# A fused block of layer norm, RWKV attention and feed-forward: a reordered opening

### What does this kernel compute?

```python
mod = (_silu(c) @ wmod).reshape(8, 6, 1, -1)          # c: 8x512, wmod: 512x3072
sa, ca, ga, sb, cb, gb = (mod[:, i] for i in range(6))
ga = (2 * (ga >= 0) - 1) * jnp.maximum(jnp.abs(ga), 0.25)   # gb likewise
h = _layernorm(x) * (1 + ca) + sa                     # x: 8x1024x512
x = x + ga * attn(h)
h = _layernorm(x) * (1 + cb) + sb
x = x + gb * ffn(h)

def attn(x):                                          # on batches of 256 tokens
    xx = pad(x)[:, :-1]                               # the token before
    xk = x * time_mix_k + xx * (1.0 - time_mix_k)     # xv, xr likewise
    k, v = xk @ Wk.T, xv @ Wv.T
    sr = sigmoid(xr @ Wr.T)
    return (sr * _wkv(-exp(time_decay), time_first, k, v)) @ Wo.T
```

### What does the change do?

Loads: the scale half of the first modulation weights comes right behind `c`, then the first x tile, the shift half, the five channel rows, the second x tile, `Wk`, `Wv`, `Wr`, the two gate weights and last `Wo` (before: channel rows, `Wk`, `Wv`, x, both modulation halves, `Wr`, `Wo`, second x, gate weights). The modulation products come before all weight transposes. The transposes of `Wk`, `Wv` and `Wr` use two banks for chunks 0 and 1 and for chunks 2 and 3 a bank that belongs to that weight's projection, and VectorE makes the leading part of chunks 2 and 3 of `Wk` and `Wv` itself. The transposes of `Wo` move behind the gate products into the first step, through `misc`, and ScalarE evicts them all. In step 0 alone the shifted part of the r mix is added by VectorE (`add_shifted`), without ScalarE's product and without the DMA, and the counts of the semaphores are shifted accordingly.

```diff
+        LOW_ORDER = ((MK, 2), (MK, 0), (MK, 3), (MK, 1), (MV, 2), (MV, 0),
+                     (MV, 3), (MV, 1), (MR, 0), (MR, 1), (MR, 2), (MR, 3))
+        def wt_bank(m, c):
+            return proj[2][:, c] if c < 2 else (proj[0], proj[1], proj[2])[m][:, c - 2]
...
             sp.dma_start(c_in, io["c"]).then_inc(c_loaded, 16)
+            sp.dma_start(wmod1[:, :, C:2 * C], wmod_rows[:, :, C:2 * C]).then_inc(wmod1_loaded[SCALE1], 16)
+            load_x(0, 0)
+            sp.dma_start(wmod1[:, :, 0:C], wmod_rows[:, :, 0:C]).then_inc(wmod1_loaded[SHIFT1], 16)
             for i, name in enumerate(("mix_k", "mix_v", "mix_r", "decay", "first")):
...
             load_x(0, 1)
-            sp.dma_start(wmod_ga, wmod_rows[:, :, 2 * C:3 * C]).then_inc(wmod_ga_loaded, 16)
+            load_weights(MK, "Wk")
+            load_weights(MV, "Wv")
+            load_weights(MR, "Wr")
+            sp.dma_start(wmod_ga[:], wmod_rows[:, :, 2 * C:3 * C]).then_inc(wmod_ga_loaded, 16)
             sp.dma_start(wmod_gb[:], wmod_rows[:, :, 5 * C:6 * C]).then_inc(wmod_gb_loaded, 16)
+            load_weights(MO, "Wo")
...
-            add_shifted_products(0)
...
+            def gates_copied(g):
+                act.wait_ge(gates_in_psum, 2)
+                nc.scalar.activation(gate_abs[:, g], misc[0:B, g], ACT.Copy).then_inc(gates_taken, 1)
+            def output_weights(c):
+                act.wait_ge(wo_in_psum, c + 1)
+                nc.scalar.activation(per["wT"][:, MO - SPLIT, c, :], misc[:, c % 2], ACT.Copy).then_inc(wo_ready, 1)
...
-            transposed_weights(0)
-            transposed_weights(1)
-            rstd_of(0)
-            normalise(0, 0)
             act.wait_ge(mod_rows_in_psum, 1)
             nc.scalar.activation(mod_rows[:, 0], proj[1][0:B, 0], ACT.Copy).then_inc(mod_rows_ready, 1)
-            modulate(0, 0, range(CT), True)
-            mixprods(0, 0, range(CT), False)
-            transposed_weights(2)
-            mix_leading(0, 0)
+            act.wait_ge(eps_ready, 4)
+            rstd_of(0)
+            normalise(0, 0)
...
+            for c in range(CT):
+                modulate(0, 0, (c,), True)
+                mixprods(0, 0, (c,), False)
+                if c == 1:
+                    transposed_weights(0, range(0, 1))
+            transposed_weights(0, range(1, 2))
+            mix_leading(0, 0, after_first=False)
+            transposed_weights(1, range(0, 1))
+            rstd_of(1)
             mixprods(0, 1, range(CT), False)
-            transposed_weights(3)
-            mix_leading(0, 1)
-            act.wait_ge(const_ready, 3)
-            shifted_products(0, False)
-            rstd_of(1)
-            mix_leading(0, 2, True)
+            transposed_weights(1, range(1, 2))
+            mix_leading(0, 1, after_first=False)
             normalise(1, 1)
+            mixprods(0, 2, range(CT), False)
+            transposed_weights(2, range(0, 2))
+            mix_leading(0, 2, after_first=False)
             state_weights(0, 0)
+            transposed_weights(2, range(2, CT))
             output_weight(0, 0, 0, False)
...
                     if not last:
                         rstd_of(s + 2)
+                        if not behind:
+                            for g in range(2):
+                                gates_copied(g)
+                            output_weights(0)
+                            output_weights(1)
...
                     inverse(u + 1, 1)
+                    if not behind:
+                        output_weights(2)
+                        output_weights(3)
...
-            transpose_weights(MK)
-            transpose_weights(MV)
             pe.wait_ge(silu_step, 3)
-            pe.wait_ge(wmod1_loaded, 16)
+            pe.wait_ge(wmod1_loaded[SCALE1], 16)
             modulation(proj[1][0:B, SCALE1], wmod1, 1).then_inc(mod_rows_in_psum, 1)
+            pe.wait_ge(wmod1_loaded[SHIFT1], 16)
             modulation(proj[1][0:B, SHIFT1], wmod1, 0).then_inc(mod_rows_in_psum, 1)
...
-            transposes(0, 0, range(2, CT), False)
-            transpose_weights(MR)
-            transpose_weights(MO)
-            pe.wait_ge(wt_lo_ready, 12)
             transposes(0, 0, range(0, 2), False)
+            transpose_weights(MK, range(0, 2))
+            transposes(0, 0, range(2, 3), False)
+            transpose_weights(MK, range(2, 3))
+            transposes(0, 0, range(3, 4), False)
+            transpose_weights(MK, range(3, 4))
+            transpose_weights(MV)
+            pe.wait_ge(wt_lo_ready, 4)
             project(0, 0, 0, 0, range(0, 1), False)
-            pe.wait_ge(mod1_ready, 2)
+            transpose_weights(MR, range(0, 2))
+            pe.wait_ge(wt_lo_ready, 8)
             project(0, 0, 0, 0, range(1, 2), False)
-            pe.wait_ge(wt_even, 2)
-            pe.wait_ge(wt_odd, 2)
-            pe.wait_ge(hT_ready, 4)
+            transpose_weights(MR, range(2, 4))
             transposes(1, 1, range(0, 2), False)
             project(0, 0, 1, 1, range(0, 1), True)
             transposes(1, 1, range(2, 4), False)
+            pe.wait_ge(wt_lo_ready, 12)
             project(0, 0, 0, 0, range(2, 3), False)
...
                     else:
-                        gates()
+                        for g in range(2):
+                            gates(g)
+                        transpose_output_weights(range(0, 2))
                     if ahead:
                         project(s + 1, 1 - h, 0, u + 2, range(0, 1), True)
                     if behind:
                         out_project(s - 1, b - 1 + h, 1 - h, range(2, 4), ahead)
+                    else:
+                        transpose_output_weights(range(2, 4))
...
+            def low_weights(m, cs, both=False):
+                for c in cs:
+                    if both:
+                        dve.wait_ge(wt_in_psum, 4 * m + c + 1)
+                        nc.vector.tensor_copy(per["wT_hi"][:, m, c, :], wt_bank(m, c)).then_inc(wt_hi_copied, 1)
+                        dve.wait_ge(wt_hi_copied, 2 * m + c - 1)
+                    else:
+                        dve.wait_ge(wt_hi_ready, min(2 * m, 4) + c + 1)
+                    nc.vector.tensor_tensor(per["wT_lo"][:, m, c, :], wt_bank(m, c), per["wT_hi"][:, m, c, :],
+                                            ALU.subtract).then_inc(wt_lo_ready, 1)
...
-            transposed_weights(0)
-            transposed_weights(1)
             stats(0, 0, 16, range(TT_), False)
...
+            stats(1, 1, 16, range(0, 1), True)
...
+            low_weights(0, range(2, 3), both=True)
+            add_shifted(0, 0, range(0, 2))
+            low_weights(0, range(0, 1))
+            low_weights(0, range(3, 4), both=True)
+            add_shifted(0, 0, range(2, 4))
+            low_weights(0, range(1, 2))
+            mix_rest(0, 0, (0, 2))
+            low_weights(1, range(2, 3), both=True)
+            low_weights(1, range(0, 1))
+            low_weights(1, range(3, 4), both=True)
+            add_shifted(0, 1, range(CT))
             neg_mean_rstd(1, True)
+            low_weights(1, range(1, 2))
+            mix_rest(0, 1, (0, 2))
             state_start(0, 0, 0)
             running_max(0, 0)
...
+            add_shifted(0, 2, range(CT))
+            low_weights(2, range(0, 2))
+            mix_rest(0, 2, (0, 2))
+            low_weights(2, range(2, 4))
```

More of the change, by code:

```diff
@@ L167, in xT_bank @@
             return (misc[:, (k + 1) % 2], up[k % 2], down[k % 2], down[k % 2])[c]
+        LOW_ORDER = ((MK, 2), (MK, 0), (MK, 3), (MK, 1), (MV, 2), (MV, 0),
+                     (MV, 3), (MV, 1), (MR, 0), (MR, 1), (MR, 2), (MR, 3))
+        def wt_bank(m, c):
+            return proj[2][:, c] if c < 2 else (proj[0], proj[1], proj[2])[m][:, c - 2]
         c_in = gate[0:B, :]
         chan_rows = state_bufs[0:5 * CT, 0, 0, 0:P]
-        w_raw = [t[:].rearrange("p a b c -> p (a b) c") for t in (gw, num, kp_er)] + [yT[:, 0]]
+        w_raw = [t[:].rearrange("p a b c -> p (a b) c") for t in (gw, num)] + [yT[:, 0], yT[:, 1]]
         wmod1 = whole[:, 0:2].rearrange("p m c t -> p (m c t)").rearrange("p (k n) -> p k n", k=CT)
-        wmod_ga = yT[:, 1]
         wmod_gb = xres
@@ L178, in network @@
         pair1 = state[:, 1].rearrange("p a i t -> p (a i t)")
+        wmod_ga = y_first
         silu_exp, silu_den, silu_rec = (
@@ L191, in network @@
         w_loaded = [sem(f"w_loaded{m}") for m in range(4)]
-        wmod1_loaded = sem("wmod1_loaded")
+        wmod1_loaded = [sem("wmod1_scale_loaded"), sem("wmod1_shift_loaded")]
         wmod_ga_loaded = sem("wmod_ga_loaded")
@@ L217, in network @@
         wt_hi_ready = sem("wt_hi_ready")
+        wt_hi_copied = sem("wt_hi_copied")
         wt_lo_ready = sem("wt_lo_ready")
-        wt_even = sem("wt_even")
-        wt_odd = sem("wt_odd")
+        wo_in_psum = sem("wo_in_psum")
+        wo_ready = sem("wo_ready")
         x_loaded = [sem("x_loaded0"), sem("x_loaded1")]
@@ L372, in residual, with load_weights @@
```

(175 more changed lines are left out.)

13 lines of the change are left out of this document (2 added, 11 removed).

### Where does the old version spend its time?

The page is one execution under the profiler, slowest core; times in us unless marked ns, Lnnn a source line. Parts: engine busy times, 40 slices in busy tenths (PEclk is TensorE's granted clock), DMA queues, the critical chain, the costliest instruction groups (busy, mean ns, idle before and its releaser), DMA issues.

```text
span 1548.4 us, 18688 instructions
## 1 busy us (share of the span) xinstructions
PE 1494.2 (96%) x6189; PEld 1136.6 (73%) x6189; DVE 1281.5 (83%) x1761; ACT 969.0 (63%) x1345; POOL 116.6 (8%) x118
## 2 busy tenths in 40 slices
PE   5789999999999999999999799999999999999997
PEld 3657776677766777667785478888888888888885
DVE  3699999999999999999976987777777777777777
ACT  4798899888899888998856633333333333333331
POOL 0011111110111101111010000000000000000011
PEclk9899999999999999999989999999999999999999
DMA  7133564445644456444736300000000000000044
GB/s 299 48 62 99 113 143 82 110 111 112 142 85 110 109 110 142 89 106 82 217 63 151 52 14 28 28 27 27 28 27 27 21 20 27 27 27 20 21 86 78
DMA packets 64757, 122.72 MB, mean 79 GB/s; under 512 B 5540, under 2 KB 21944, under 8 KB 64464
## 3 DMA queue, kind: packets, MB, share of 16 engines
q0 software_dynamic: 23488, 52.44, 20.4%
q1 hardware_dynamic: 41232, 69.81, 13.1%
HBM read 68.72 MB, written 37.78 MB: 69 GB/s over the span
## 4 chain that ended last, share of the span: by engine, by line
PE 89%; DVE 5%; ACT 4%; issue 1%; DMA 1%; SPq 0%; DVEq 0%; ACTq 0%; POOLq 0%
PE misc L1005 13%; PE proj L982 10%; PE proj L983 10%; PE proj L984 10%; PE proj L857 6%; PE proj L859 6%; PE proj L858 6%; PE proj L927 4%; PE proj L929 4%; PE proj L928 4%; PE misc L929 4%; PE misc L928 4%; PE misc L927 4%; PE misc L962 2%; DMA whole<-in_wmod 1%
## 5 line engine op out<-in xcount | busy, mean ns | idle before, releaser
L982 PE MATMUL proj<-mix_hi,wT_hi 128*128 128x512 f32 x768 | 316.5, 412 | 4.6 <-DVE mix_lo L1364 4.6
L983 PE MATMUL proj<-mix_lo,wT_hi 128*128 128x512 f32 x768 | 301.5, 393 | 0.0
L984 PE MATMUL proj<-mix_hi,wT_lo 128*128 128x512 f32 x768 | 301.5, 393 | 0.0
L593 ACT ACTIVATE hq<-hq 128x512 f32<-128x512 f32 x128 | 80.6, 630 | 282.6 <-DVE hq L1254 147.5
L1005 PE MATMUL misc<-wT,yT 128*128 128x512 f32 x512 | 226.6, 596 | 2.5 <-DVE xres L1438 2.5
L1005 PEld LDWEIGHTS misc<-wT,yT 128*128 128x128 f32 x512 | 97.4, 191 | 114.1 <-issue 111.8
L857 PE MATMUL proj<-xq_hi,w1q_hi 128*128 128x512 f32 x448 | 175.8, 392 | 3.4 <-DVE xq_lo L1233 1.8
L982 PEld LDWEIGHTS proj<-mix_hi,wT_hi 128*128 128x128 f32 x768 | 146.1, 190 | 41.1 <-DVE mix_lo L1364 8.5
L859 PE MATMUL proj<-xq_hi,w1q_lo 128*128 128x512 f32 x448 | 174.3, 389 | 0.0
L983 PEld LDWEIGHTS proj<-mix_lo,wT_hi 128*128 128x128 f32 x768 | 146.2, 190 | 34.9 <-issue 6.4
L984 PEld LDWEIGHTS proj<-mix_hi,wT_lo 128*128 128x128 f32 x768 | 145.6, 190 | 31.1
(11 more groups left out here) (184 smaller groups left out, 2877.1 us busy)
## 6 DMA issues: line engine op xcount, KB each, us to landing
xin<-in_x SPq DMA_DIRECT2D x16, 1024.0 KB, 5.2
num<-state POOLq DMA_DIRECT2D x32, 512.0 KB, 5.4
whole<-y_first POOLq DMA_DIRECT2D x30, 512.0 KB, 4.6
out<-xres POOLq DMA_DIRECT2D x30, 512.0 KB, 5.6
w1q<-in_w SPq DMA_DIRECT2D x32, 256.0 KB, 2.9
w2raw<-in_w SPq DMA_DIRECT2D x16, 512.0 KB, 3.4
y_rest<-out SPq DMA_DIRECT2D x3, 1024.0 KB, 5.6
whole<-in_wmod SPq DMA_DIRECT2D x1, 2048.0 KB, 14.2
```

Source lines behind the costliest of these rows:

```text
L982: nc.tensor.matmul(proj[m][:, i], hi, mix_hi[:, m, c], start=(c == 0), stop=False)
L983: nc.tensor.matmul(proj[m][:, i], hi, mix_lo[:, m, c], start=False, stop=False)
L984: last = nc.tensor.matmul(proj[m][:, i], lo, mix_hi[:, m, c], start=False, stop=(c == CT - 1))
```

### What were the times without the change?

| what | us |
|---|---|
| median of 3 runs | 1548.67 (1544.14 to 1550.02) |
| the profiled execution, its own time | 1550.17 |
| its span in the trace | 1548.4 |
| TensorE matmul busy in the span | 1494.2 (96%) |
| VectorE busy | 1281.5 (83%) |
| ScalarE busy | 969.0 (63%) |
| TensorE's share of the chain that ended last | 89% |

### Faster or slower?

The changed kernel took 1532.18 us (median of 4 runs, 1530.27 to 1533.61), the kernel before, run beside it, 1547.91 us: 15.73 us less, a ratio of 0.99 with a 95% interval of 0.9877 to 0.9924. The profiled execution has a span of 1531.8 us, against 1548.4 before.

What follows compares the result with a forecast made beforehand. The prediction took TensorE as never idle for long from about 110 us, with a chain of other engines deciding the opening before its last gap; 11 + 4 - 3 = 12 us saved gave 1536.5 us, range 1527 to 1545.

Steps and rivals of the forecast that it cites:

- the end of TensorE's last gap in the opening: Mark at 107.28 us before, where a projection waits for mix_lo; the opening is worth only the time this comes earlier.
- Modulation products earlier, 11 us: Opening loads: second half of modulation weights near 12 us, products done near 17 instead of 27.80 us, about 11 us saved.
- 4 us more up to the first scan: Before the denominators' first scan: VectorE adding shifted products instead of a 4.76 us DMA, plus own transpose banks, may give 4 us.
- VectorE's four added copies: Before the first scan: copies on VectorE that lose some of what the DMA's removal and own banks give; no separate size.
- About 3.5 us, taken as 3 in the sum: ScalarE before TensorE is full: two gate copies and four output-weight evictions, 594 ns each, give back about 3.5 us.
- The way to slower: Between first and second step: output weights' transposes wait mutually, delaying second-step projections, ending at 1553 us; slower by over 0.5%: 0.05.

### Why was the prediction right, and where its terms were off?

The changed kernel took 1532.18 us, inside the forecast range and 4.3 us below the forecast of 1536.5. The forecast was read from one mark, the end of TensorE's last gap in the opening, and that reading holds: the mark moved from 107.28 to 91.55 us, 15.73 us, and the medians by as much. Behind the mark TensorE is not quite full, as the forecast took it to be, but it stands idle for 24.9 us before and 24.5 us after, so this cancels.

The main cause of the outcome: the chain through VectorE and ScalarE ahead of the first scan of the denominators starts earlier and is shorter, so that this scan begins at 51.38 instead of 69.34 us. Of these 18.0 us, 12.3 are the modulation products, which end earlier, and 5.7 the stretch behind them. What each part of the change does shows in that stretch, from VectorE's copy of the modulation row to the scan:

| kernel | us from the modulation row to the first scan |
|---|---|
| before | 41.50 |
| before, with only the loads, products and normalisation put first | 50.26 |
| changed, with the r mix of the first step made by ScalarE and a DMA again | 40.45 |
| changed | 35.77 |

With the early modulation alone the transposes of `Wk` and `Wv`, formerly done while the loads came in, stand on the chain, and 8.8 of the 12 us come back: that kernel took 1545.05 us, 2.6 less than the kernel before beside it. The new order, in which VectorE's and ScalarE's shares of the transposes lie between the mixing operations, takes that loss away again (50.26 to 40.45 us), and the addition by VectorE in place of the DMA brings the rest. Taken back one at a time, the old order of loads cost 8.3 us (1540.46 us) and the r mix by ScalarE and DMA 6.0 us (1538.20 us). The early modulation pays only together with the new order: at the end of the last gap it gains 3.20 us by itself, the rest of the change with the old loads 5.68 us, and all together 15.73 us.

Point by point, the sum being 11 + 4 - 3 = 12 us (1548.67 less 12 is 1536.7, given as 1536.5):

- *Modulation products earlier, 11 us.* Right: they ended at 15.50 instead of 27.80 us, 12.3 us. The second half of the weights landed at 11.85 us, as estimated. It was not said that the second x tile has to come early as well: with the old loads it landed at 26.42 us, and VectorE, which takes its statistics ahead of the modulation rows, waited for it.
- *4 us more up to the first scan, from the r mix without its DMA and from banks of the transposes' own.* The size was too small, 5.7 us, and the banks were the wrong half of the step: with two shared banks and otherwise nearly the same order the kernel took 1532.84 us, as fast within the spread of the runs. The other half, the r mix without its DMA, moved the first scan by 5.24 us and the time by 6.0. The addition does not leave the chain when VectorE makes it: the running maximum's subtraction ends at 41.41 us, VectorE's four additions take 2.66 us more, and only then can ScalarE make the second half of the r mix's leading part, at whose end, 45.15 us, the state weights begin. VectorE's four added copies, which the forecast named as a loss, stand on the chain with some 0.6 us each.
- *About 3.5 us, taken as 3 in the sum, given back by gate copies and output weights on ScalarE.* Right in kind, a little large: from the first clamp of the second pair's output weights (`out_weight`, 73.01 us) to the end of the last gap it took 18.54 us, and before 16.10 (91.18 to 107.28), so 2.4 us. One gate copy, a wait for TensorE's transposes and two evictions lie on the chain there; the second gate copy falls into that wait and the other two evictions behind the gap. What the sum left out is that the same weights' transposes and evictions stood on the old chain too, from 44.14 to 46.42 us, so by the traces this move is about even; it was not tried by itself.
- *The way to slower, TensorE and ScalarE waiting for each other over the output weights, 1553 us.* It did not happen: TensorE waited 0.77 us there. The same kind of fault showed elsewhere: with two shared banks and the last two chunks of `Wv` put behind the first k projection, VectorE stood 7.14 us and the kernel took 1541.39 us, 8.6 more than with them ahead.

All three terms erred in the same direction, so the forecast owes nothing to errors that cancel; what it credited to the banks was the DMA's.

What is left open is which part of the new order takes the loss of the early modulation away: VectorE's copies of the leading parts, the place of these copies between the additions, the place of the running maximum, or the late `Wo`. None of these was undone alone.

### What carries over to other kernels?

Ahead of a steady state that one engine fills, the value of an opening is the end of that engine's last gap; follow the chain back from there, and check a forecast by whether that one mark moves as the total does. An early load pays only if the work that used to hide behind the late one finds another place off the chain. And with every engine in a fixed order, look at which full engine would stand behind a moved instruction: two chunks behind a projection cost 7 to 9 us here, while more banks for an engine that was waiting anyway bought at most 0.6.

### What did the runs show of the hardware?

- While the opening loads were coming, the core took in 408 GB/s with the DMA engines all busy (1.05 in the windows view, 20 to 30 us), so a megabyte costs some 2.6 us (1,048,576 bytes by 408 GB/s) and the place of a load in the queue can be priced by the megabytes ahead of it. The Trainium skill, "DMA: Bandwidth & Descriptors", section Specifications, gives a fabric ceiling of 435 GB/s, with which the trace agrees, and a limit of about 358 GB/s for one core from the memory, half of what two cores share, which the trace of this one core exceeds.
- The accumulating DMA of 512 KB between two SBUF tiles took 4.76 us on the chain, in the kernel before and with the r mix by DMA alike. The Trainium skill, "DMA: Bandwidth & Descriptors", section Anatomy of one DMA — SWDGE (gpsimd) path, fits 2.0 us plus bytes by 436 GB/s for a DMA that GpSimd issues; an estimate from it is 3.2 us. The measurement is longer and decides; no run here shows why.
- After the last gap, in which TensorE stood idle for 5.13 us, the projections started 0.43 us apart at a granted clock of 0.50 (92 to 95 us), the lower of the two levels, 1.2 GHz, and then 0.23 us apart at 1.00 (96 to 100 us), 2.4 GHz. By an estimate from these starts, eight of them at the lower level make some 1.6 us (8 x 0.20) that the gap cost beyond its own length.
